# One stationary tile for both parts of the values in an attention stage, with a head's halves added on VectorE

### What is the reference?

```python
# x: (2, 512, 512), ctx: (2, 8192, 512), all float32
x = x + xattn(layernorm(x), ctx, ctx, ctx)          # gelu(x ctx^T) * (x ctx^T), times ctx
# the part that the change touches: 8 heads of 64, one shared k and v
xn = layer_norm(x, norm_w, norm_b)
q = (xn @ Wq).reshape(b, n, 8, 64).transpose(0, 2, 1, 3) * 64 ** -0.5
k, v = split(xn @ Wkv)                              # 64 columns each
attn = softmax(einsum('bhid,bjd->bhij', q, k))
out = einsum('bhij,bjd->bhid', attn, v)             # 512 rows, 64 columns for each head
x = x + layer_norm(out.reshape(b, n, 512) @ Wo, out_norm_w, out_norm_b)
x = x + moe(layernorm(x))                           # top 2 of 8 experts, silu(x Wg) * (x Wu), times Wd
```

### What does the change do?

The values' high and low parts stand side by side in one stationary tile of 128 columns. Two matmuls, by the low and by the high part of the probabilities, put the high values' product in the upper 64 rows of a bank and the low values' product in the lower 64, one bank for each head. ScalarE copies the lower half out, VectorE adds it to the upper half into the head's half of `o_pair`, ScalarE rounds the pair from there two units later than before, and GpSimd takes the remainder (VectorE for the last pair of each batch). The roundings of a projected q pair, and of the second batch's k, come one unit later. The product of low values and low probabilities is now included. The zero columns and their clearing are gone; one bank of the norm's transposes is another, with its waits moved.

```diff
-        vp_hi, vp_lo = split_sb(b_, "vp", [P, TB, 3, DH])
+        vp = sb(b_, "vp", [P, TB, 2, DH], F32R)
+        o_low, o_pair = sb(b_, "o_low", [P, S]), sb(b_, "o_pair", [P, S])
...
+        def head_out(u):
+            w = u - OUT_LAG + 1
+            return w // TB if w >= 0 and w % TB == TB - 1 else None
...
         # GpSimd
+            def oT_lo_step(b, p):
+                pool.wait_ge(oT_hi_done, PAIRS * b + p + 1)
+                nc.gpsimd.tensor_tensor(q_o[:, p, 1, :], o_pair[:], f32(q_o[:, p, 0, :]), ALU.subtract).then_inc(oT_lo_done, 1)
...
+                    p = pair_out(u - 3)
+                    if p is not None:
+                        oT_lo_step(b, p)
+                oT_lo_step(b, PAIRS - 2)
...
         # ScalarE
-                        for p in q_at(u - r):
+                        for p in q_at(u - 1 - r):
                             q_hi(b, p, (r,))
...
-                    p = pair_out(u)
+                    h = head_out(u)
+                    if h is not None:
+                        act.wait_ge(pv_done, HEADS * b + h + 1)
+                        if HEADS * b + h >= 1:
+                            act.wait_ge(o_summed, HEADS * b + h)
+                        nc.scalar.activation(o_low[0:DH, :], HEAD_OUT[h % 2][DH:P, :], ACT.Copy).then_inc(o_low_done, 1)
+                    p = PAIRS - 1 if u == PIPE - 1 else pair_out(u - 2)
                     if p is not None:
-                        act.wait_ge(pv_done, HEADS * b + 2 * p + 2)
-                        nc.scalar.activation(q_o[:, p, 0, :], HEAD_OUT[p % 2][:, :], ACT.Copy).then_inc(oT_hi_done, 1)
+                        act.wait_ge(o_summed, HEADS * b + 2 * p + 2)
+                        nc.scalar.activation(q_o[:, p, 0, :], o_pair[:], ACT.Copy).then_inc(oT_hi_done, 1)
...
         # VectorE
-                    p = pair_out(u - 1)
-                    if p is not None:
-                        dve.wait_ge(oT_hi_done, PAIRS * b + p + 1)
-                        V.tensor_tensor(q_o[:, p, 1, :], HEAD_OUT[p % 2][:, :], f32(q_o[:, p, 0, :]),
-                                        ALU.subtract).then_inc(oT_lo_done, 1)
+                    h = head_out(u - 1)
+                    if h is not None:
+                        dve.wait_ge(o_low_done, HEADS * b + h + 1)
+                        if h % 2 == 0 and PAIRS * b + h // 2 >= 1:
+                            dve.wait_ge(oT_lo_done, PAIRS * b + h // 2)
+                        own = slice(h % 2 * DH, (h % 2 + 1) * DH)
+                        V.tensor_tensor(o_pair[own, :], HEAD_OUT[h % 2][0:DH, :], o_low[0:DH, :], ALU.add).then_inc(o_summed, 1)
...
         # TensorE
                         if j == 0:
                             pe.wait_ge(probT_lo_done, TB * (HEADS * b + h + 1))
-                            n = PAIRS * b + h // 2
-                            if h % 2 == 0 and n >= 2:
-                                pe.wait_ge(oT_lo_done, n - 1)
-                        pad = slice(1, 3) if h % 2 == 0 else slice(0, 2)
-                        last = product(HEAD_OUT[(h // 2) % 2][:, :],
-                                       [((vp_hi[:, j, pad].rearrange("p a d -> p (a d)"),
-                                          vp_lo[:, j, pad].rearrange("p a d -> p (a d)")),
-                                         (probT_hi[:, h % 2, j, :], probT_lo[:, h % 2, j, :]))],
-                                       start=h % 2 == 0 and j == 0, stop=h % 2 == 1 and j == TB - 1)
+                            if HEADS * b + h >= 2:
+                                pe.wait_ge(o_summed, HEADS * b + h - 1)
+                            if h == 1:
+                                pe.wait_ge(proj_lo_done, LOS * b + split_to(2))
+                        v_both = vp[:, j].rearrange("p r d -> p (r d)")
+                        nc.tensor.matmul(HEAD_OUT[h % 2][:, :], v_both, probT_lo[:, h % 2, j, :], start=(j == 0), stop=False)
+                        last = nc.tensor.matmul(HEAD_OUT[h % 2][:, :], v_both, probT_hi[:, h % 2, j, :],
+                                                start=False, stop=(j == TB - 1))
```

More of the change, by code:

```diff
@@ L85, in build @@
         Q_BANK = ((bank[2], bank[4], bank[5], bank[7]), (bank[7], bank[4], bank[5], bank[7]))
-        NORM_BANKS = ((bank[7], bank[7], bank[7], bank[6]), (bank[2], bank[3], bank[4], bank[2]))
+        NORM_BANKS = ((bank[7], bank[7], bank[7], bank[6]), (bank[2], bank[3], bank[6], bank[2]))
         Y_OF = (bank[2:4] + bank[0:2], (bank[0], bank[1], bank[6], bank[4]))
@@ L249, in build @@
         cross_done, cross_added = sem("cross_done"), sem("cross_added")
-        w_hi_done, w_lo_done, pads_zero = sem("w_hi_done"), sem("w_lo_done"), sem("pads_zero")
+        w_hi_done, w_lo_done = sem("w_hi_done"), sem("w_lo_done")
         proj_done, proj_hi_done, proj_lo_done = sem("proj_done"), sem("proj_hi_done"), sem("proj_lo_done")
@@ L256, in build @@
         prob_turned, probT_hi_done, probT_lo_done = sem("prob_turned"), sem("probT_hi_done"), sem("probT_lo_done")
+        o_low_done, o_summed = sem("o_low_done"), sem("o_summed")
         pv_done, oT_hi_done, oT_lo_done = sem("pv_done"), sem("oT_hi_done"), sem("oT_lo_done")
@@ L318, in build @@
         PIPE = UNITS + OUT_LAG
+        def head_out(u):
+            w = u - OUT_LAG + 1
+            return w // TB if w >= 0 and w % TB == TB - 1 else None
         def pair_out(u):
-            w = u - OUT_LAG + 1
-            return w // (2 * TB) if w >= 0 and w % (2 * TB) == 2 * TB - 1 else None
+            h = head_out(u)
+            return h // 2 if h is not None and h % 2 == 1 else None
         ADD_AT, B_STAT_AT, B_SCALE_AT = 0, 4, 10
@@ L516, in _ @@
                     ctx_lo(4 * i + k, k)
-            for w in (vp_hi, vp_lo):
-                for side in (0, 2):
-                    nc.gpsimd.memset(f32(w[:, :, side, :]), 0.0).then_inc(pads_zero, 1)
+            def oT_lo_step(b, p):
+                pool.wait_ge(oT_hi_done, PAIRS * b + p + 1)
+                nc.gpsimd.tensor_tensor(q_o[:, p, 1, :], o_pair[:], f32(q_o[:, p, 0, :]), ALU.subtract).then_inc(oT_lo_done, 1)
             def b_bias(t):
@@ L756, in v_hi @@
                     act.wait_ge(pv_done, HEADS)
-                nc.scalar.activation(vp_hi[:, :, 1, :], V_BANK[b][:, 0:TB * DH].rearrange("p (t d) -> p t d", t=TB),
+                nc.scalar.activation(vp[:, :, 0, :], V_BANK[b][:, 0:TB * DH].rearrange("p (t d) -> p t d", t=TB),
                                      ACT.Copy).then_inc(v_hi_done, 1)
@@ L822, in _ @@
                         xT_hi_tile("bc"[b], (TB, 0)[b] + t, NORM_BANKS[b])
-                    p = pair_out(u)
+                    h = head_out(u)
+                    if h is not None:
[4 more added lines that the diff above has]
+                    p = PAIRS - 1 if u == PIPE - 1 else pair_out(u - 2)
                     if p is not None:
-                        act.wait_ge(pv_done, HEADS * b + 2 * p + 2)
-                        nc.scalar.activation(q_o[:, p, 0, :], HEAD_OUT[p % 2][:, :], ACT.Copy).then_inc(oT_hi_done, 1)
-                    if b == 0 and u == KV_AT:
+                        act.wait_ge(o_summed, HEADS * b + 2 * p + 2)
+                        nc.scalar.activation(q_o[:, p, 0, :], o_pair[:], ACT.Copy).then_inc(oT_hi_done, 1)
+                    if b == 0 and u == KV_AT + 1:
                         k_hi(1)
@@ L1091, in v_lo @@
                 dve.wait_ge(v_hi_done, b + 1)
-                V.tensor_tensor(vp_lo[:, :, 1, :], V_BANK[b][:, 0:TB * DH].rearrange("p (t d) -> p t d", t=TB),
-                                f32(vp_hi[:, :, 1, :]), ALU.subtract).then_inc(v_lo_done, 1)
+                V.tensor_tensor(vp[:, :, 1, :], V_BANK[b][:, 0:TB * DH].rearrange("p (t d) -> p t d", t=TB),
+                                f32(vp[:, :, 0, :]), ALU.subtract).then_inc(v_lo_done, 1)
             def q_lo(b, p, halves=(0, 1)):
@@ L1165, in _ @@
                     for r in range(2):
-                        for p in q_at(u - 1 - r):
+                        for p in q_at(u - 2 - r):
                             q_lo(b, p, (r,))
@@ L1180, in _ @@
                         V.tensor_tensor(rw[:, :, 1, :], rw_raw[:], f32(rw[:, :, 0, :]), ALU.subtract).then_inc(rw_lo_done, 1)
+                dve.wait_ge(oT_hi_done, PAIRS * (b + 1))
+                dve.wait_ge(oT_lo_done, PAIRS * (b + 1) - 1)
+                V.tensor_tensor(q_o[:, PAIRS - 1, 1, :], o_pair[:], f32(q_o[:, PAIRS - 1, 0, :]),
+                                ALU.subtract).then_inc(oT_lo_done, 1)
                 if b == 0:
@@ L1523, in logits @@
                 return last
-            pe.wait_ge(pads_zero, 4)
             for b in range(B):
@@ L1573, in _ @@
                             pe.wait_ge(exp_done, B * UNITS)
-                        if (b, t) == (1, 2):
-                            pe.wait_ge(oT_lo_done, B * PAIRS - 1)
                         if (b, t) == (1, TB - 1):
@@ L1589, in _ @@
                         k_and_v(1)
```

(4 more changed lines are left out.)

### Where does the old version spend its time?

The page is one execution under the profiler, slowest core; times in us unless marked ns, Lnnn a source line. Parts: engine busy times, 40 slices in busy tenths (PEclk is TensorE's granted clock), DMA queues, the critical chain, the costliest instruction groups (busy, mean ns, idle before and its releaser), DMA issues.

```text
span 1351.9 us, 18180 instructions
## 1 busy us (share of the span) xinstructions
PE 1315.1 (97%) x6075; PEld 1083.0 (80%) x6075; DVE 870.2 (64%) x1174; ACT 682.5 (50%) x943; POOL 398.8 (30%) x338
## 2 busy tenths in 40 slices
PE   6999999999999999999999898999999999999997
PEld 5888888888888888888886676787888888888886
DVE  5644444444485444444445857877999999999994
ACT  3333333333344333333335757752878877877874
POOL 2222222222255222222223626727322222112211
PEclk9999999999999999999999999998999999999999
DMA  7223222222222222222210000323435841466300
GB/s 257 94 104 106 101 93 93 93 93 93 94 94 94 94 102 106 101 93 93 93 63 0 1 1 0 133 87 133 133 100 189 304 150 27 150 217 216 91 9 1
DMA packets 51065, 138.39 MB, mean 102 GB/s; under 512 B 5440, under 2 KB 5952, under 8 KB 51008
## 3 DMA queue, kind: packets, MB, share of 16 engines
q1 hardware_dynamic: 45776, 127.17, 26.1%
q0 software_dynamic: 5232, 10.50, 3.8%
HBM read 223.63 MB, written 10.22 MB: 173 GB/s over the span
## 4 chain that ended last, share of the span: by engine, by line
PE 91%; DVE 5%; ACT 2%; issue 1%; DMA 0%; POOLq 0%; SPq 0%; ACTq 0%
PE bank L1381 28%; PE bank L1383 28%; PE bank L1382 28%; PE bank L1389 4%; DVE activated L1155 1%; DVE probT_lo L1162 1%; PE bank L1541 1%; PE bank L1613 1%; ACT prob L806 1%; PE bank L1542 1%; DVE q_o L1099 0%; ACT probT_hi L800 0%; DVE gu_lo L1082 0%; DMA x_res<-in_x 0%; PE bank L1643 0%
## 5 line engine op out<-in xcount | busy, mean ns | idle before, releaser
L475 POOL TENSOR_TENSOR ctxN_lo<-ctxN_raw,ctxN_hi 128x512 fp32r<-128x512 f32 x128 | 165.3, 1291 | 505.3 <-DVE ctxN_hi L984 505.3
L990 DVE TENSOR_TENSOR hid<-bank,activated 128x512 f32<-128x512 f32 x128 | 88.4, 691 | 277.8 <-ACT activated L683 277.8
L683 ACT ACTIVATE activated<-bank 128x512 f32<-128x512 f32 x128 | 76.6, 598 | 361.3 <-PE bank L1383 361.3
L1381 PE MATMUL bank<-xT_hi,ctxT_lo 128*128 128x512 f32 x512 | 200.5, 392 | 2.1 <-DVE ctxT_lo L977 2.1
L1382 PE MATMUL bank<-xT_lo,ctxT_hi 128*128 128x512 f32 x512 | 199.8, 390 | 0.0
L1383 PE MATMUL bank<-xT_hi,ctxT_hi 128*128 128x512 f32 x512 | 199.7, 390 | 0.0
L1381 PE MATMUL bank<-ctxN_hi,hidT_lo 128*128 128x512 f32 x512 | 199.4, 389 | 0.1
L1383 PE MATMUL bank<-ctxN_hi,hidT_hi 128*128 128x512 f32 x512 | 199.2, 389 | 0.0
L1382 PE MATMUL bank<-ctxN_lo,hidT_hi 128*128 128x512 f32 x512 | 199.2, 389 | 0.0
L1082 DVE TENSOR_TENSOR gu_lo<-raw,gu_hi 128x2048 fp32r<-128x2048 f32 x69 | 156.4, 2292 | 10.1 <-ACT gu_hi L743 4.9
L1381 PE MATMUL bank<-gu_hi,xT_lo 128*128 128x512 f32 x376 | 149.0, 396 | 1.3 <-issue 0.5
(11 more groups left out here) (237 smaller groups left out, 2408.6 us busy)
## 6 DMA issues: line engine op xcount, KB each, us to landing
raw<-in_gate_up SPq DMA_DIRECT2D x69, 1024.0 KB
ctxT_raw<-in_ctx_turned SPq DMA_DIRECT2D x64, 512.0 KB, 3.7
ctxN_raw<-in_ctx_rows SPq DMA_DIRECT2D x64, 512.0 KB, 4.6
wo_raw<-in_gate_up SPq DMA_DIRECT2D x23, 1024.0 KB
xn<-in_down SPq DMA_DIRECT2D x23, 1024.0 KB
x_res<-in_down SPq DMA_DIRECT2D x23, 1024.0 KB
out_x<-x_res SPq DMA_DIRECT2D x8, 256.0 KB, 2.5
xn_rows<-xn SPq DMA_DIRECT2D x8, 256.0 KB, 2.3
```

Source lines behind the costliest of these rows:

```text
L475: nc.gpsimd.tensor_tensor(ctxN_lo[:, k % 2, :], ctxN_raw[:, (k // 2) % 2, k % 2, :], f32(ctxN_hi[:, k % 2, :]), ALU.subtract).then_inc(ctx ...
L683: nc.scalar.activation(activated[:, k % 2, :], X1[k % 2][:, :], ACT.Gelu_apprx_tanh).then_inc(gelu_done, 1)
L990: V.tensor_tensor(hid[:, k % 2, :], X1[k % 2][:, :], activated[:, k % 2, :], ALU.mult).then_inc(hid_done, 1)
L1381: nc.tensor.matmul(out_ap, l_lo, r_hi, start=start and i == 0, stop=False)
```

### How long did it take before?

| | |
|---|---|
| median of 3 runs | 1352.54 us (1350.85 to 1353.61) |
| the profiled execution | 1353.64 us, its span 1351.9 us |
| TensorE busy | 1315.1 us, 97% of the span, 6075 matmuls |
| VectorE busy | 870.2 us, 64%, 1174 instructions |
| ScalarE busy | 682.5 us, 50%, 943 instructions |
| GpSimd busy | 398.8 us, 30%, 338 instructions |
| chain that ended last | PE 91%, DVE 5%, ACT 2%, issue 1% |

### Did it help?

The kernel needs nearly the same time, 0.4% more.

| | before | changed |
|---|---|---|
| median of 5 runs | 1353.58 us | 1357.97 us |
| lowest to highest | 1350.85 to 1353.81 | 1356.86 to 1359.67 |
| the profiled execution, its span | 1353.64, 1351.9 us | 1359.26, 1357.3 us |
| TensorE matmuls, busy | 6075, 1315.1 us | 6011, 1307.6 us |
| VectorE busy | 870.2 us | 877.2 us |

The changed kernel is slower: ratio 1.004, 95% interval 1.0029 to 1.0051, which is 5.4 us (3.9 to 6.9); the means of the five times differ by 5.3 us, the medians by 4.4. The 64 matmuls are gone, and yet both batches of the attention stage take longer.

The account below looks back on a forecast made before the run. TensorE was taken to lead the attention stage narrowly, with about half the chain of waits. Matmuls -7.4, VectorE's extra work +1.5 and the end +0.5 gave about -5.5 us: 1347 us, range 1340 to 1354.

Parts of the forecast that it names:

- Half of 14.7 us lands (-7.4): Attention stage: 64 value matmuls of 0.23 us leave TensorE, 14.7 us of work; half shortens the kernel, -7.4 us.
- a step would come down to VectorE's cost: Attention steps wholly on TensorE: fall from about 1.6 to 1.4 us, below VectorE's step cost, so the bound passes there.
- the two stretches by which it put TensorE in the lead: Two 20 us attention stretches: TensorE busy 18.54 and 18.23 us, VectorE 14.89 and 17.46; TensorE leads, but only just.
- +1.5: Attention stage: VectorE carries 7 us more, half on the chain (+3.5), but some fills its gaps, so +1.5 us.
- credited 4 us for the remainders that leave VectorE: Attention stage: six of a pair's eight subtractions move from VectorE to GpSimd, about -4 us on VectorE.
- The strongest way to the other side: Attention hand-overs: 16 stalls of about 1 us plus VectorE's 7 us eat the gain, 1357 us; slower given 0.17.
- The end +0.5 us: Last pair's chain, two operations longer at each batch's end: covered in the first, about 0.5 us bare in the second.

### Why was the prediction wrong?

It forecast 1347 us, 5.5 us faster; the change made the kernel 5.4 us slower by the ratio of 1.004 (1353.58 to 1357.97 us in medians). The main cause is that in most units of the attention stage TensorE does not set the pace, while VectorE is without a gap in about half of them, and the change takes work from TensorE and gives some to VectorE and ScalarE. With only the matmuls left out the kernel gained 4.3 us; with each head's copy and add, and GpSimd taking the pair's remainder (its low part), beside them it stood at +2.3 us, so these cost 6.6 us; with q's and k's roundings one unit later as well it stood at +5.4 us, another 3.1. Each ratio's interval is about 1.2 to 1.8 us to either side, so a difference of two of them is known to about 2 us.

**"Half of 14.7 us lands (-7.4)."** Measured -4.3 us. The half was read from the shares of TensorE's lines on the chain of waits. In the kernel before, that chain runs over all five matmuls of a unit even at 750 to 755 us, though VectorE was busy 9.00 of 9.00 us between 748 and 757 us; with a matmul less these units still took 2.33 us. Two loops of work took nearly the same time there, the chain named one of them, and taking from it brought nothing. Of the 41 unit-to-unit intervals from unit 10 on, where the lighter steps lie, 27 stayed as they were within 0.03 us; the twelve that shortened are those in which TensorE had no gap. The prediction did say that a step would come down to VectorE's cost, but the two stretches by which it put TensorE in the lead, 760 to 780 and 860 to 880 us, hide where VectorE had it already. The stretch before them, in the kernel before (TensorE, its weight loads, VectorE, ScalarE, GpSimd, clock):

```profile
740.00:760.00 20.00, 16.27 (x80) 11.89 (x80) 19.19 (x42) 15.33 (x34) 12.66 (x13) 1.00 0.00 0
```

**The head's copy and add, "+1.5", as VectorE would fill its gaps.** This is the largest failed term: with the remainders moved it cost 6.6 us. The durations of copy and add were right (0.59 and 0.68 us, 9.5 and 10.9 us in all), what they cost was not. Cut down to sixteen columns, with every wait kept, they gave back 3.8 us; 2.8 us stayed with two tiny operations a head, their waits and the remainder on GpSimd. Which of the two, copy or add, costs more was not separated. The prediction also credited 4 us for the remainders that leave VectorE. That direction was right: with six of them on VectorE again the kernel was 2.3 us slower than with them on GpSimd. But the move brought a wait of its own, of VectorE for GpSimd's remainder: 0.7 us once in the changed kernel, and 1.90 us in the kernel with copy and add cut down to sixteen columns, where the remainder stood behind a bias and a scaling.

**The later roundings of q and k were not priced at all.** They move no work and looked like slack. Put alone on the kernel before they cost 3.8 us; taken out of the changed kernel they gave 3.1 back. Nearly all of it is one place: at the first batch's unit 22 TensorE writes the next rows' transposes into the bank of the last q pair and must have q's low part first. It stood 3.29 us instead of 1.02 and then ran at half clock for some 3.5 us; three units took 9.16 us instead of 5.79. Filled with matmuls, the stall left the clock whole and these units took 7.87 us, but the kernel was no faster; in its profile the clock fell at other places, and whether that alone took the gain is not shown.

**"The strongest way to the other side ... 1357 us".** The slower case was named, with 0.17, and its time is close to the measured one. The nearness is in part luck. Its own terms, 16 us of stalls and 7 us of VectorE against 14.7 us saved, would give some 1361 us and not 1357, and 16 stalls of 1 us were too dear: with copy and add cut down to sixteen columns, waits and remainder came to 2.8 us. It held that the work of copy and add comes on top, which it did; the later roundings, 3.1 us, were not in it.

**"The end +0.5 us."** From the last exponential to the router's logits the profile has 31.61 us against 30.86, +0.75. But with only q's and k's roundings put back, which leaves the end as it is in the changed kernel, the same stretch took 30.71 us, and without copy and add 30.19. One profile of each does not settle a term of 0.5 us; it was at least not far off.

On moving an elementwise operation to GpSimd the Trainium skill, page "GPSIMD Engine Reference", section "Engine selection", says that one with two inputs is about twice as slow there as on VectorE. The traces agree: 1.33 us in the mean against 0.69 us for the same subtraction. The Trainium skill's page "Perfetto Trace Analysis", section "Optimizing Scalar/DVE Operations", says that such a move may make sense where VectorE is saturated, but might not help since the two share a read port. Here it helped by 2.3 us, with q's and k's roundings at their former units.

### What carries over to other kernels?

Before a saving on one engine of a software pipeline is priced, take the interval of each unit and see which engine has no gap in it; the share of a line on the chain of waits said nothing here where a second engine was as full. Do not let work that goes to the engine without gaps vanish in gaps seen elsewhere: here 8.3 us less on VectorE, with 6.6 us less on ScalarE, were worth 3.8 us. Price an in-order hand-over between engines on top of it. "One unit later" is not free: look up who waits for the moved result, above all where a bank is used again.

### What did the runs show of the hardware?

TensorE's granted clock fell to half (1.2 GHz) behind each of the two new stalls, of 3.29 and 1.85 us. The length of one stall does not tell: with q's and k's roundings back and the remainder on VectorE, TensorE stood 1.85 us ahead of 773.30 us, and the clock was 1.00 until 780 us. Where the first of the new stalls was filled with matmuls the clock stayed whole, and falls came at places where the changed kernel had none. The falls of this kernel were thus not a fixed set that one can remove one by one.

In the kernel with the remainder on VectorE, two of its six subtractions of two tiles in SBUF took longer than the 0.68 to 0.69 us of the other four: 1.13 and 1.40 us. Each began while GpSimd was at a scaling, and during the other four GpSimd did nothing. VectorE and GpSimd, from two answers of the timeline by engine:

```profile
785.91 1.04 POOL L552 TENSOR_TENSOR prob<-prob,row_inv 128x512 f32<-128x512 f32 x1 [0.81 <-DVE row_inv L1172]
786.37 1.13 DVE L1195 TENSOR_TENSOR q_o<-o_pair,q_o 128x512 fp32r<-128x512 f32 x1
...
875.79 2.05 POOL L552 TENSOR_TENSOR prob<-prob,row_inv 128x512 f32<-128x512 f32 x2
876.99 1.40 DVE L1195 TENSOR_TENSOR q_o<-o_pair,q_o 128x512 fp32r<-128x512 f32 x1
...
877.79 1.72 POOL L514 TENSOR_TENSOR x_res<-x_res,ob_row 128x512 f32<-128x512 f32 x1
```

Both subtractions end 0.55 us after the scaling does (786.95 and 877.84 us), as if they had begun their work only then. The addition of GpSimd that follows the second took 1.72 us instead of 1.28 and ends 1.12 us after the subtraction. The Trainium skill, page "SBUF — State Buffer", section "SBUF: two separate sides", describes a port pair that the two engines hold by turns for a whole instruction, and the trace fits it in all six; no run was made for it.
